# Another order of work in the first step, at four graph attentions and at the eighth aggregation tile

## What was changed

Only the order of instructions, the place of some buffers in memory and the waits change; the arithmetic is the same. In every FFN step DVE's `g_low` of piece 0 stands ahead of its work on the eighth aggregation tile, and (but for steps 0 and 23) POOL's `g_low` of piece 1 ahead of the last layer-norm pair. In four steps' preparation (q = 0, 7, 30, 31) the second score row goes to the `FB` banks instead of `RB`, half of the units are carried into the step itself, and own tables are used. In step 29 the values of GAT 7 are interleaved with the tiles. In step 0 the low parts of the weights come in four pieces, later.

```diff
+FREE_FB = {0, 7, 30, 31}
+TAIL = {30, 31}
+HALF_CARRY = {0, 7, 30, 31}
+RB_CARRY = {0, 30, 31}
-MAX_FL = {7: (0, 1), 8: (2, 3), 9: (4, 5), 10: (6, 7)}
+MAX_FL = {7: (0, 1), 8: (2, 3), 9: (4,), 10: (5, 6), 11: (7,)}
-SHIFT_FC = {7: (0,), 8: (1,), 9: (2, 3), 10: (4, 5), 11: (6, 7)}
+SHIFT_FC = {7: (0,), 8: (1,), 9: (2,), 10: (3,), 11: (4,), 12: (5,), 13: (6,), 14: (7,)}
...
+    if q == 30:
+        return dict(col=None, ct=0, s1=1, sj=1, row=MAX_TA, units=UNITS_TA, shift=SHIFT_TA)
+    if q == 31:
+        return dict(col=1, ct=2, s1=4, sj=3, row=MAX_TB, units=UNITS_TB, shift=SHIFT_TB)
+    if q == 8:
+        return dict(col=None, ct=0, s1=2, sj=4, r2=3, row=MAX_F8, units=UNITS_FE, shift=SHIFT_FE)
+    if q == 7:
+        return dict(col=None, ct=0, s1=1, sj=1, row=MAX_G6, units=UNITS_G6, shift=SHIFT_G6)
...
+    if k in HALF_CARRY:
+        return {1: (8, 9, 10, 11), 2: (12, 13), 3: (14, 15)}
...
+        def row_bank(q):
+            return FBB if q in FREE_FB else RB
... POOL, ffn_step
+                    g_low(k, 1)
+                    ln_rstd(LN1, i, 3)
-                ln_rstd(LN1, i, 3)
                 early = k + 1 not in VERY_LATE
                 for n in range(NF):
-                    if n % 2 == 1:
+                    if n % 2 == 1 and not (n == 1 and low_first):
                         g_low(k, n)
... POOL, gat_step (k = 29)
-                    for t in range(NT):
-                        x1_add(gat, t)
+                    for t in range(HT):
+                        x1_add(gat, t)
+                    affine(LN2, k - 1, 4)
+                    affine(LN2, k - 1, 5)
+                    final(g, 0)
... DVE, ffn_step
                     if t == 7:
                         prepare(k, 7)
+                        g_low(k, 0)
                     residual1(k, t)
...
-                    if k == 0 and t in (1, 3):
-                        w0_low(t // 2)
+                    if k == 0 and t in (3, 5, 6):
+                        w0_low((3, 5, 6).index(t))
...
-                    if n % 2 == 0:
+                    if n % 2 == 0 and n > 0:
                         g_low(k, n)
+                    if k == 0 and n == 1:
+                        w0_low(3)
... DVE, gat_step
+                    if gat is not None and t >= 5:
+                        gat_low(gat, t - 5)
                     elu_a(k, t)
...
+                    if gat is not None and t in (1, 2, 4, 5):
+                        gat_statistics(gat, (1, 2, 4, 5).index(t))
... DVE and PE, before step 0
-            for u in TO12:
+            for u in range(NT):
                 score(0, u)
... PE, gat_step
-                        if t == 7:
-                            gat_product(gat, 0)
-                        if t >= 6:
-                            gat_transpose(gat, t - 6)
+                        if t >= 5:
+                            gat_product(gat, t - 5)
+                        if t >= 4:
+                            gat_transpose(gat, t - 4)
```

More of the change, by code:

```diff
@@ L78, in variant @@
 def variant(q):
-    return "late" if q in LATE else "very late" if q in VERY_LATE else "ahead" if q in AHEAD else "early"
+    return "tail" if q in TAIL else "late" if q in LATE else "very late" if q in VERY_LATE else "ahead" if q in AHEAD else "early"
+HALF_CARRY = {0, 7, 30, 31}
+RB_CARRY = {0, 30, 31}
 CARRY = {0} | {k for k in range(1, STEPS) if is_gat(k - 1) or k in VERY_LATE}
@@ L104 @@
 UNITS_FC = {11: (0, 1), 12: (2, 3), 13: (4, 5), 14: (6, 7), 15: (8, 9), 16: (10, 11), 17: (12, 13, 14, 15)}
+MAX_TA = {1: (0,), 2: (1, 2), 3: (3, 4), 4: (5,), 5: (6,), 6: (7,)}
+SHIFT_TA = {4: (0, 1), 5: (2, 3), END: (4, 5, 6, 7)}
+UNITS_TA = {6: (0, 1), 7: (2, 3), END: (4, 5, 6, 7)}
+MAX_TB = {3: (0,), 4: (1, 2), 5: (3, 4), 6: (5, 6), 7: (7,)}
+SHIFT_TB = {6: (0, 1), 7: (2, 3), END: (4, 5, 6, 7)}
+UNITS_TB = {7: (0, 1), END: (2, 3, 4, 5, 6, 7)}
+MAX_F8 = {4: (0,), 5: (1, 2), 6: (3,), 7: (4, 5), 8: (6,), 9: (7,)}
+MAX_G6 = {2: (0,), 3: (1, 2), 4: (3, 4), 5: (5, 6), 6: (7,)}
+SHIFT_G6 = {5: (0, 1), 6: (2, 3), END: (4, 5, 6, 7)}
+UNITS_G6 = {6: (0, 1), 7: (2, 3), END: (4, 5, 6, 7)}
 MAX_GL = {4: (0, 1), 5: (2, 3), 6: (4, 5), 7: (6, 7)}
@@ L261, in build @@
         OB = [ps(f"OB{i}", [P, 512]) for i in range(2)]
-        FB = [ps(f"FB{i}", [P, 512]) for i in range(2)]
+        FBB = ps("FBB", [P, N])
+        FB = [FBB[:, i * HALF:(i + 1) * HALF] for i in range(2)]
         RB = ps("RB", [P, N])
@@ L482, in step, with diagonal @@
                 g, l = ORDER[k]
+                def diagonal(gg):
+                    if gg > 0:
+                        sp.wait_ge(dg_step, 9 * gg)
+                    sp.dma_start(dgi[:, :], adj[gg].rearrange("i j -> (i j)")[0:N * N:N + 1]
+                                 .rearrange("(t p) -> p t", p=P), allow_slow_non_contiguous=True)\
+                        .then_inc(dg_ready, 16)
                 if k in GAT_AT:
@@ L646, in ffn_step @@
                     tail(k - 1)
-                if k + 1 in VERY_LATE and raw is not None:
+                low_first = not (k + 1 in VERY_LATE and raw is not None)
+                if not low_first:
                     for j in range(NT // 2):
                         ln_rstd(LNR, raw, j)
-                        if j >= 1:
-                            ln_rstd(LN1, i, j - 1)
                         self_edges(raw, 2 * j)
+                        ln_rstd(LN1, i, j)
                         self_edges(raw, 2 * j + 1)
@@ L699, in gat_step @@
                 gat = GAT_AT.get(k)
+                if gat is not None:
+                    i = fi(k - 1)
+                    ln_rstd(LN2, i, 2)
+                    ln_rstd(LN2, i, 3)
+                    for t in range(HT):
[3 more added lines that the diff above has]
+                    final(g, 0)
+                    affine(LN2, k - 1, 6)
+                    affine(LN2, k - 1, 7)
+                    ln_rstd(LNG, gat, 0)
+                    final(g, 1)
+                    x1_add(gat, 4)
+                    x1_add(gat, 5)
+                    ln_rstd(LNG, gat, 1)
+                    final(g, 2)
+                    x1_add(gat, 6)
+                    x1_add(gat, 7)
+                    final(g, 3)
+                    ln_rstd(LNG, gat, 2)
+                    final(g, 4)
+                    ln_rstd(LNG, gat, 3)
+                    for t in range(5, NT):
+                        final(g, t)
+                    return
                 if not is_gat(k - 1):
                     tail(k - 1)
-                if gat is not None:
-                    for t in range(NT):
-                        x1_add(gat, t)
                 for t in range(NT):
[L706 to L710, removed]
+                    final(g, t)
             def biases():
@@ L853, in opening @@
                 first = NT if k in CARRY else NT + 2
-                kept = [u for us in carried(k).values() for u in us] if is_gat(k) else []
+                kept = [u for us in carried(k).values() for u in us] if is_gat(k) or k in HALF_CARRY else []
                 for u in range(NT, 2 * NT):
@@ L877, in closing @@
                         return
+                    if k + 1 in HALF_CARRY:
+                        for u in range(2 if k == 29 else 0, NT):
+                            exps(k + 1, u)
+                        shifts(k, END)
+                        return
                     shifts(k, END)
@@ L888, in ffn_step @@
                 for t in range(NT):
+                    if k in HALF_CARRY:
+                        for u in carried(k).get(t, ()):
+                            exps(k, u)
                     if raw is not None and k + 1 in VERY_LATE and t % 2 == 1:
@@ L894, in ffn_step @@
                         normalise_pair(LN1, k, t // 2 - 1)
-                    if tabs["s1"] == t and (t > 1 or k in CARRY):
+                    if tabs.get("r2", tabs["s1"]) == t and (t > 1 or k in CARRY):
                         r2_copy(k + 1)
@@ L913, in ffn_step @@
                         ht_high(k, 3)
-                    if k < 2 and n in (3, 11):
-                        piece_high(2 * k + n // 11)
+                    if k < 2 and n in (5, 12):
+                        piece_high(2 * k + n // 12)
                     if tabs["s1"] == 8 + n:
@@ L942, in gat_step @@
                 opening(k)
+                if gat is not None:
+                    elu(g, 0)
+                    elu(g, 1)
+                    r2_copy(k + 1)
+                    elu(g, 2)
+                    elu(g, 3)
+                    normalise_pair(LNG, gat, 0)
+                    elu(g, 4)
+                    shifts(k, 4)
+                    gat_pair(gat, 0)
+                    normalise_pair(LNG, gat, 1)
+                    elu(g, 5)
+                    shifts(k, 5)
+                    gat_values(gat, 0)
+                    gat_pair(gat, 1)
+                    normalise_pair(LNG, gat, 2)
+                    elu(g, 6)
+                    gat_values(gat, 1)
+                    gat_pair(gat, 2)
```

(139 more changed lines are left out.)

47 lines of the change are left out of this document (27 added, 20 removed).

## The computation

```
h = relu(layernorm(x))
for l in 0..2:                                    # per graph
    s = si[:, None] + sj[None, :] + attn_b[l];  s = leaky_relu(s, 0.2);  s = -inf where no edge
    agg = softmax(s) @ h
    h1  = layernorm(h + agg) * g1 + beta1
    h   = layernorm(h1 + gelu(h1 @ W1 + b1) @ W2 + b2) * g2 + beta2
x1 = x + h
Wh = relu(layernorm(x1)) @ W                      # GAT
out = x1 + elu(softmax(masked leaky_relu(e_i + e_j)) @ Wh)
```

## Baseline

| | before |
|---|---|
| time, median of 3 | 2628.86 us (2627.74 to 2633.87) |
| time of the profiled execution | 2635.33 us |
| its span | 2633.6 us |
| PE busy | 2320.5 us, 88% |
| DVE, ACT, POOL busy | 70%, 60%, 48% |
| chain that ended last, by engine | PE 55%, DVE 24%, issue 8%, ACT 8%, POOL 6%, DMA 1% |

### One profiled run, no edit

How to read it: one execution, slowest core, us unless ns; L and a number is a source line. 1 busy time by engine, 2 the same in 40 slices (tenths; PEclk the granted TensorE clock), 3 DMA queues, 4 the chain that set the end, 5 groups by cost and what they waited for, 6 DMA issues and landing times.

```text
span 2633.6 us, 41679 instructions
## 1 busy us (share of the span) xinstructions
PE 2320.5 (88%) x14721; PEld 1733.9 (66%) x14721; DVE 1848.1 (70%) x4914; ACT 1579.8 (60%) x2426; POOL 1271.1 (48%) x2199
## 2 busy tenths in 40 slices
PE   4888999988899988998989989899878899999968
PEld 4566666766666666776766757667666677666646
DVE  8476678548777686776876868767757676666755
ACT  4366565645666575565766566656637566656544
POOL 3345455644275344663455542745526455545511
PEclk9899999999999999999999999999989999999988
DMA  6212021101220112110211101301131010100000
GB/s 209 103 41 85 6 74 55 57 1 48 73 73 5 37 57 80 57 41 1 89 53 53 41 32 58 101 5 41 41 96 53 5 41 9 37 9 21 23 12 31
DMA packets 66222, 128.57 MB, mean 49 GB/s; under 512 B 12985, under 2 KB 53213, under 8 KB 62942
## 3 DMA queue, kind: packets, MB, share of 16 engines
q1 hardware_dynamic: 66014, 125.90, 14.2%
HBM read 111.20 MB, written 14.68 MB: 48 GB/s over the span
## 4 chain that ended last, share of the span: by engine, by line
PE 55%; DVE 24%; issue 8%; ACT 8%; POOL 6%; DMA 1%; DVEq 0%; SPq 0%; POOLq 0%; ACTq 0%
PE OB L1484 36%; PE FB L1484 12%; DVE pw L1133 5%; DVE mj L1109 3%; PE RB L1484 3%; ACT nms L816 3%; DVE junk L1049 3%; DVE st L998 2%; PE TH L1484 2%; DVE gT L1147 2%; DVE xc L1025 1%; DVE junk L1054 1%; ACT gT L793 1%; POOL rs L581 1%; PE TH L1525 1%
## 5 line engine op out<-in xcount | busy, mean ns | idle before, releaser
L1484 PE MATMUL OB<-xx,pw 128*128 128x257 f32 x4096 | 960.0, 389 | 22.2 <-DVE xc L1025 13.1
L1484 PEld LDWEIGHTS OB<-xx,pw 128*128 128x128 f32 x4096 | 771.4, 193 | 163.4 <-DVE xc L1025 19.6
L1484 PE MATMUL FB<-hT,wb 128*128 128x512 f16 x2304 | 568.5, 385 | 73.9 <-DVE gT L1147 57.3
L1484 PE MATMUL OB<-wb,gT 128*128 128x256 f16 x4608 | 574.1, 275 | 27.6 <-DVE xc L1025 18.1
L1484 PEld LDWEIGHTS OB<-wb,gT 128*128 128x128 f16 x4608 | 450.4, 99 | 168.3 <-DVE xc L1025 23.1
L612 POOL TENSOR_TENSOR gT<-g,gT 128x512 f16<-128x512 f32 x192 | 227.8, 1187 | 418.4 <-ACT gT L793 417.1
L1484 PEld LDWEIGHTS FB<-hT,wb 128*128 128x128 f16 x2304 | 213.0, 99 | 289.4 <-DVE gT L1147 67.5
L799 ACT ACTIVATE pw<-pw,sj 128x512 f32<-128x512 f32 x512 | 334.0, 711 | 57.5 <-DVE pw L1133 57.0
L757 ACT ACTIVATE xc<-xc,nb,rs 128x256 f32<-128x256 f32 x384 | 212.6, 590 | 234.0 <-POOL nb L584 233.9
L576 POOL TENSOR_SCALAR ve<-mv 128x2 f32<-128x2 f32 x256 | 60.0, 234 | 606.5 <-DVE mv L1001 594.2
L1133 DVE SCALAR_TENSOR_TENSOR pw<-r2s,sj,RB 128x512 f32<-128x512 f32 x446 | 315.7, 738 | 43.7 <-PE RB L1484 43.0
(11 more groups left out here) (118 smaller groups left out, 2644.6 us busy)
## 6 DMA issues: line engine op xcount, KB each, us to landing
wb<-w_scratch SPq DMA_DIRECT2D x19, 2048.0 KB, 7.9
adjst<-in_adj SPq DMA_DIRECT2D x56, 512.0 KB, 4.3
xx<-in_x SPq DMA_DIRECT2D x16, 512.0 KB, 5.5
nm<-in_L_gnn_W SPq DMA_DIRECT2D x6, 1024.0 KB, 8.6
gb<-in_L_gnn_g SPq DMA_DIRECT2D x48, 128.0 KB, 2.8
adjst<-in_x SPq DMA_DIRECT2D x6, 1024.0 KB, 11.1
out_x<-adjst SPq DMA_DIRECT2D x48, 128.0 KB, 1.7
pw<-in_adj SPq DMA_DIRECT2D x4, 1024.0 KB, 9.9
```

The source lines that it names most:

```text
L1484: return pe.matmul(o, lhsT, rhs, start=first, stop=last)
```

## A guess before measuring

TensorE, busy for 88% of the span, was taken as the bound. Gains of 41, 12, 5, 4 and 3 us sum to 65 us, less 8 us for reappearing waits: 2572 us predicted, range 2548 to 2602 us.

## Timing with the edit

Faster: a run takes 2.6% less time than it did.

The changed kernel takes 2561.89 us (median of 4, 2558.94 to 2563.84), beside 2631.0 us of the kernel before (median of 4): the ratio is 0.9737, with a 95% interval of 0.972 to 0.9754. The profiled execution has a span of 2557.2 us, 76.4 us less than the one of before; it was the fastest of its four, so differences of the two traces add up to some 7 us more than the medians.

What follows compares the result with a forecast made beforehand.

Steps and rivals of the forecast that it cites:

- The eighth tile: 24 FFN steps: piece 0's low half ahead of the tile ends TensorE's 1.60 us wait; 1.7 us each, 41 us.
- The way to the other side: Low half waits for late GELU in most steps, delaying the residual; carried units stall fifth tile; 2653 us, slower 0.04.
- The last attentions: Last graph: interleaving its values gives back about 12 us, separate score banks in steps 30 and 31 about 5 us.
- The first step and the first attention: First step: moving weights' low parts and four units reorders VectorE's work, perhaps 4 us; first attention another 3 us.
- What reappears elsewhere: Over the whole kernel: 8 us taken off the 65 us sum for waits that reappear elsewhere.

Runs made afterwards that it cites:

- the first experiments: Four runs against the kernel before (2634.08 us): eighth-tile order in 23 steps, 2630.87 us; plus two tables, 2608.62; plus GpSimd's layer-norm order, 2575.35; that order alone, 2599.43.

## Looking back

### Why the prediction was right in its number and wrong in its reasons

The prediction gave 2572 us, with a range of 2548 to 2602 us; measured were 2561.89 us. The direction and the size hold, but the sum behind them does not, and the number came out by luck: the largest term of the sum was nearly absent, and the two largest real ones were not in it.

The main cause of the gain is GpSimd's order of layer norms in the steps 0 and 23, a part of the change that its description does not mention. Made directly behind the raw pair of the same tiles instead of one raw pair later, it alone takes the kernel from 2634.08 to 2599.43 us (ratio 0.9858), half of the whole gain; added upon the order at the eighth tile and the two changed tables it took 33 us (2608.62 to 2575.35 us). Before, a finished pair of statistics stood in GpSimd's queue behind a pair that needed a tile not yet multiplied, and TensorE, which needs the norm for its transposes, waited for it: 24.3 us over the span before, 1.5 us after. In the trace with this order alone the steps 0 and 23 shrink by 21.0 and 17.5 us; 12.5 and 11.5 us of that are TensorE's idle time and the rest, 8.5 and 6.0 us, is the same matmuls at a granted clock of 0.98 instead of 0.88 and 0.90. The Trainium skill, "TensorE: Matmul & The Clock Gate", section "HAM oscillation — how this bites in real kernels", describes this coupling for waits on DMA: a wait puts the clock back to its lower level, and the next stretch of work starts slow. The trace agrees in part: with the order at the eighth tile alone, six matmuls of a hidden piece took 2.41 us behind a wait of 2.12 us in step 13, but 1.47 us behind one of 2.17 us in step 26.

Point by point:

- **The eighth tile, 41 us forecast.** The prediction counted 1.7 us in each of 24 steps, because TensorE waited 1.60 us ahead of hidden piece 2 for a low half that VectorE made only behind its work on the eighth aggregation tile. Here it failed, at "That time lies on TensorE's own path, so most of it should reach the end". The stall was seen rightly, and it is gone. But with the low half put ahead of the tile and nothing else, in 23 steps, the kernel took 2630.87 instead of 2634.08 us (ratio 0.9986), 3 us less; in 21 steps, without 0 and 23, it took 2619.76 instead of 2633.34 us (ratio 0.9951): about 13 us, 0.6 us a step instead of 1.7. The low half of the next even piece is hardly earlier, so TensorE waits 1.0 to 2.2 us two pieces later in 20 of these steps. In step 12 the low half of piece 2 began 7.00 us after the last tile's reciprocal before, and 6.59 us with the new order. What holds it is VectorE's row maximum in the late steps (1 to 3 and 25 to 27) and ScalarE's GELU in the others: with this low half put ahead of the row maximum as well, the kernel gained another 10 us (2610.03 us), nearly all of it in the late steps.
- **The way to the other side.** It was described rightly, a low half that waits for a late GELU and holds back the residual, but expected in most steps or in none. It happened in two of the 23 steps: in the steps 0 and 23 VectorE stood for 7.71 us, and in step 23 the reciprocal of the last tile came 5 us late. Those two steps cost about 10 us, as the run without them shows (2619.76 us). The GELU was late because ScalarE, whose queue has layer norms ahead of it, waited for GpSimd (10.65 us in step 23), so the two parts of the change meet here. The stall is still in the whole change: VectorE stands for 4.86 and 5.13 us there, and the steps 0 and 23 take 111.6 and 91.5 us, where GpSimd's order alone had them at 95.4 and 88.4 us. The whole change without the new low-half order in these two steps was not run, so what that would give is not shown.
- **The tables, not in the sum.** One row maximum less between two low halves in six steps, and one shifted mask instead of two ahead of a GELU in four: 22 us (from 2630.87 us with the eighth tile alone to 2608.62 us).
- **The last attentions, 17 us forecast.** In the traces steps 28 to 31 are 17.8 us shorter with the whole change than with the eighth tile, the tables and GpSimd's order alone. The size fits, but it was read from one execution of each and not timed alone; by the ratios (0.9772 with these three parts, 0.9737 with the whole change) all that is left of the change is worth some 9 us. Against the kernel before, step 29, where the last graph's values are made, gave more than was said (33.5 us), and 30 and 31, which take over score units, took back 15.1 us instead of giving 5.
- **The first step and the first attention, 4 and 3 us forecast.** By the traces neither gained; they were not timed alone. Against the kernel with the three parts, the stretch ahead of step 0 is 3.8 us shorter and step 0 is 8.6 us longer; in it TensorE waits 2.47 us at the fifth tile for the exponentials of units that were carried along, and 2.91 us instead of 1.78 us ahead of piece 2. The steps 5, 6 and 7 around the first attention are 250.0 us before and 250.4 us after: step 5 gives 11.8 us, 6 and 7 take 12.3 us.
- **What reappears elsewhere, 8 us.** Far too small: of 21 stalls of 1.60 us that went, 34 us together, about 25 us came back two pieces later (TensorE's waits for this low half fell from 57.3 to 48.2 us over the span), and about 10 us more were paid in the steps 0 and 23.

So a term of 41 us, of which 3 were measured, stood in for 55 us (22 and 33) that were overlooked. The reading went wrong ahead of the arithmetic: the 24.3 us of transposes waiting for a layer norm stood in the trace's list of waits, and the reorder of that loop in the full diff; neither stands among the rows or the lines of the diff that were picked out, and the two were not put together.

### What to carry to other kernels

A stall that is removed on the busiest engine is worth only what its next input allows: before pricing it, follow the same resource one round further (here the low half of piece 2) and see whether that comes earlier too. In an in-order queue, put each piece of work behind what it needs and nothing that comes later; a finished input behind an unfinished one cost 35 us in two of 32 steps, more than 0.6 us in each of 21 steps gave. And move an instruction ahead only where its input is ready at that point in every step: the same line that helped in 21 steps held VectorE 7.71 us in two others.

### What the runs showed of the hardware

The clock's share was larger than expected. Over the whole change TensorE's busy time fell by 20.6 us with the same matmuls, more than a quarter of the difference of the two spans. This is not one execution's: the mean granted clock was 0.971 to 0.977 in the 13 executions of the kernel before that were timed beside the first experiments, and 0.983 to 0.985 in the four of the whole change. It moved with small waits too: in the steps 9, 13, 17 and 21 the granted clock was 0.98 with the order at the eighth tile alone (a wait of 2.12 us ahead of piece 4 in step 13) and 1.00 with the two tables added (1.08 us). But a wait does not settle it: the steps 26 and 27 kept a clock of 1.00 with 2.17 us at the same place. The dips are not the same in every execution: step 9 had a clock of 1.00 in the trace of the kernel before and 0.98 in that of the GpSimd order alone, where nothing of that step was changed, so single steps carry about 1.7 us of it.
